# Second expert biases added per tile on VectorE, stream stored by group, Gelu table loaded ahead

**Profile.** How to read it: one execution, slowest core, us unless ns; L and a number is a source line. 1 busy time by engine, 2 the same in 40 slices (tenths; PEclk the granted TensorE clock), 3 DMA queues, 4 the chain that set the end, 5 groups by cost and what they waited for, 6 DMA issues and landing times.

```text
span 718.9 us, 13701 instructions
## 1 busy us (share of the span) xinstructions
PE 563.7 (78%) x4135; PEld 399.1 (56%) x4136; DVE 451.2 (63%) x1194; ACT 309.9 (43%) x645; POOL 263.5 (37%) x275
## 2 busy tenths in 40 slices
PE   4867784698599688998847145789999999999990
PEld 3755143253366455575625143577777777877760
DVE  4698599644676398268696838636555656555550
ACT  2666685275743233335544413034434343434330
POOL 2252533110310146006357273214544454565421
PEclk9879557588799979999859555589999999999996
DMA  8600800000000029806987889802232322222324
GB/s 269 219 1 1 117 1 0 1 0 1 0 1 1 0 33 195 125 1 64 155 120 100 89 136 118 190 17 47 46 46 45 44 44 44 44 44 44 44 31 131
DMA packets 48019, 46.99 MB, mean 65 GB/s; under 512 B 6022, under 2 KB 42090, under 8 KB 47947
## 3 DMA queue, kind: packets, MB, share of 16 engines
q0 software_dynamic: 33216, 31.36, 32.5%
q1 hardware_dynamic: 14763, 15.12, 6.7%
HBM read 49.66 MB, written 11.47 MB: 85 GB/s over the span
## 4 chain that ended last, share of the span: by engine, by line
PE 56%; DVE 20%; ACT 7%; issue 4%; DVEq 4%; DMA 3%; POOL 2%; ACTq 1%; SPq 0%; POOLq 0%
PE ps L2236 15%; PE ps L1770 13%; PE ps L2244 9%; PE ps L2246 5%; PE ps L2021 3%; DVE stats L1172 2%; DVE EWS L1324 2%; PE ps L1957 2%; DVE EWS L1326 2%; DVE EWS L1315 1%; POOL EWS L608 1%; DVE acc L1412 1%; PE ps L2220 1%; DMA split_rows<-EWS 1%; PE ps L1953 1%
## 5 line engine op out<-in xcount | busy, mean ns | idle before, releaser
L2236 PE MATMUL ps<-xT,EWS 128*128 128x128 bf16 x1872 | 159.2, 223 | 5.6 <-DVE xT L1681 4.3
L2236 PEld LDWEIGHTS ps<-xT,EWS 128*128 x1872 | 132.5, 99 | 43.1 <-issue 8.0
L1151 ACT ACTIVATE hid<-ps,expert_b 128x128 f32<-128x128 f32 x312 | 84.6, 382 | 109.7 <-PE ps L2236 109.6
L2244 PE MATMUL ps<-EWS,hid 128*128 x312 | 118.5, 382 | 2.0 <-DVE hid L1700 1.6
L772 POOL DMA_INDIRECT sum_rows<-rows_out,dst_now x39 | 69.9, 1794 | 113.6 <-DVE src_now L1691 79.8
L2246 PE MATMUL ps<-EWS,hid 128*128 x312 | 85.5, 274 | 0.0
L1681 DVE COPY xT<-ps 128x512 bf16<-128x512 bf16 x39 | 16.5, 423 | 78.3 <-PE ps L2220 78.3
L594 POOL TENSOR_SCALAR rstd<-moments 128x4 f32<-128x4 f32 x28 | 11.6, 413 | 119.3 <-DVEq L1176 119.0
L763 POOL DMA_INDIRECT rows_in<-split_rows,src_now x39 | 41.3, 1058 | 33.2 <-DVE src_now L1691 22.6
L1700 DVE TENSOR_TENSOR hid<-hid 128x1024 bf16<-128x1024 f32 x39 | 48.0, 1230 | 3.9 <-issue 1.4
L649 POOL TENSOR_SCALAR EWS<-EWS 128x1024 bf16<-128x1024 f32 x16 | 17.5, 1095 | 83.6 <-ACT EWS L939 75.9
(11 more groups left out here) (275 smaller groups left out, 1120.6 us busy)
## 6 DMA issues: line engine op xcount, KB each, us to landing
EWS<-in_L_ffn_W_dram POOLq DMA_DIRECT2D x64, 256.0 KB, 9.1
res<-in_x_dram SPq DMA_DIRECT2D x4, 512.0 KB, 7.9
res<-EWS POOLq DMA_DIRECT2D x4, 512.0 KB, 9.7
acc<-f2b_s POOLq DMA_DIRECT2D x4, 512.0 KB, 8.0
split_rows<-EWS SPq DMA_DIRECT2D x4, 512.0 KB, 9.0
sum_rows<-res SPq DMA_DIRECT2D x4, 512.0 KB, 4.4
EWS<-in_L_ffn_w_dram SPq DMA_DIRECT2D x1, 1024.0 KB, 9.1
stage_in<-in_L_ffn_w_dram SPq DMA_DIRECT2D x1, 1024.0 KB, 11.2
```

What stands on the lines that cost most here:

```text
L1151: last = act.activation(hid[:, v, m * P:(m + 1) * P], bank(2 + 2 * v + m // 4)[:, (m % 4) * P:(m % 4 + 1) * P], ACT.Gelu_apprx_tanh, bias= ...
L2236: last = pe.matmul(dst, lhsT, rhs, start=(n == 0), stop=(n == len(terms) - 1))
L2244: pe.matmul(at, hid16[:, v, 0, m, :], expert_w2_at(EWS, e, m, 2, DC, H, D), start=(m == 0), stop=False)
```

**Starting point.**

| what | value |
|---|---|
| time, median of 3 runs | 718.22 us (714.3 to 720.2) |
| the profiled execution: its time, its span | 720.6 us, 718.9 us |
| PE busy | 563.7 us (78%) |
| DVE busy | 451.2 us (63%) |
| ACT busy | 309.9 us (43%) |
| POOL busy | 263.5 us (37%) |
| granted TensorE clock, mean | 0.846 |
| chain that ended last | PE 56%, DVE 20%, ACT 7%, issue 4%, DVEq 4%, DMA 3%, POOL 2% |

**Computes.**

```python
def _L1_ffn_ref(x, Wg, bg, W1, b1, W2, b2):
    gate_scores = softmax(x @ Wg + bg)
    topk_scores, topk_idx = top_k(gate_scores, 2)
    topk_scores = topk_scores / (sum(topk_scores) + 1e-08)
    combine_w = einsum('bsk,bske->bse', topk_scores, one_hot(topk_idx, 8))
    output = zeros_like(x)
    for e in range(8):
        h = gelu(x @ W1[e] + b1[e])
        y = h @ W2[e] + b2[e]          # b2[e]: the second bias of expert e
        output = output + y * combine_w[..., e:e + 1]
    return output
...
x = x + tanh(g_xattn[1]) * _L1_xattn_ref(_layernorm(x), ctx, ...)
x = x + tanh(g_ffn[1]) * _L1_ffn_ref(_layernorm(x), ...)
```

**Patch.** The second biases of all experts are broadcast to every partition early, into a buffer that is free by then. In the expert loop VectorE starts each tile's output rows with the expert's second bias times the row weight, then adds both halves of the product. The transposes, products and additions of the second biases leave the routing. The stream is stored by group as soon as it is final, `stage_end` no longer waits for the split rows' store (GpSimd does, ahead of the last expert's loads), a Gelu of one column stands ahead of the loop on ScalarE, and GpSimd's order of roots, bias additions and loads in the last batch is another.

```diff
@@ sync @@
+            sp.wait_ge(su_tern, 2)
+            vec(stage_in[:].rearrange("p a n -> p (a n)"), e2b.rearrange("e d -> (e d)"), in_b2)
...
+            def store_base(b, g):
+                sp.wait_ge(d_n4, GB * b + g + 1)
+                t = TB * b + G * g
+                sp.dma_start(sum_tiles[:, t:t + G, :], res[:, t:t + G, :]).then_inc(base_stored, 16)
+
             for b in range(B):
                 for g in range(GB):
                     store_split(b, g)
-            sp.wait_ge(d_stored, 16 * GB * B)
+                for g in range(GB):
+                    store_base(b, g)
             stage_end(sp, END_3)
             sp.wait_ge(r_combine, 1)
             sp.dma_start(split_rows[:, D:RW].rearrange("(t p) n -> p t n", p=P), combine[:]
                          ).then_inc(gates_stored, 16)
-            for n in range(NT // 4):
-                sp.wait_ge(r_b2_in, n + 1)
-                sp.dma_start(sum_tiles[:, 4 * n:4 * n + 4, :], res[:, 4 * n:4 * n + 4, :]).then_inc(base_stored, 16)
@@ gpsimd, last batch @@
                         for n in range(EARLY, E - 1):
                             load_high(n)
-                        d_rsqrt(y, 0, 1)
-                        add_bias(y, 0)
-                        d_rsqrt(y, 1, 1)
-                        add_bias(y, 1)
-                        load_low(11, EARLY * EBLK)
+                        for g in range(GB):
+                            d_rsqrt(y, g, 1)
+                        load_low(11, 17)
+                        for g in range(GB):
+                            add_bias(y, g)
+                        d_rsqrt(y, 0, 2)
+                        load_low(17, EARLY * EBLK)
+                        d_rsqrt(y, 1, 2)
+                        load_low(EARLY * EBLK, EARLY * EBLK + 2)
...
-            load_low(EARLY * EBLK, EARLY * EBLK + LATE)
+            load_low(EARLY * EBLK + 2, EARLY * EBLK + LATE)
...
+            pool.wait_ge(d_stored, 16 * GB * B)
             load_high(E - 1)
             load_low((E - 1) * EBLK, E * EBLK)
@@ scalar @@
-            act.wait_ge(r_cT_psum, 1)
-            for n in range(NT // 4):
-                last = act.activation(combineT[:, 4 * n:4 * n + 4, :].rearrange("e t p -> e (t p)"),
-                                      ps[0:E, 4 + n, :], ACT.Copy)
-            last.then_inc(r_cT, 1)
             negate((E - 1) * EBLK, E * EBLK)
+
+            act.activation(unread[:], zero_col[:], ACT.Gelu_apprx_tanh)
@@ vector, take_y @@
                 u = j[1] % U
-                dve.wait_ge(m_y_psum, j[0] + 1)
+                e = dve.value_load(tile_expert[0:1, bass.ds(j[0], 1)], min_val=0, max_val=E - 1)
                 if stored is not None:
                     dve.wait_ge(m_out[u], 16 * stored)
                 dve.tensor_copy(dst_now[:, u:u + 1], dst_row[:, bass.ds(j[0], 1)])
                 y, w = bank(1 + 6 * (j[1] % 2)), row_weight[:, j[1] % WR:j[1] % WR + 1]
-                dve.tensor_scalar(rows_out[:, u, :], y[:, 0:D], w, None, ALU.mult)
-                dve.drain()
-                dve.scalar_tensor_tensor(rows_out[:, u, :], y[:, D:2 * D], w, rows_out[:, u, :], ALU.mult, ALU.add
-                                         ).then_inc(m_y, 1)
+                dve.tensor_scalar(rows_out[:, u, :], second_bias[:, bass.ds(e, 1), :].rearrange("p o d -> p (o d)"),
+                                  w, None, ALU.mult)
+                dve.drain()
+                dve.wait_ge(m_y_psum, j[0] + 1)
+                for part in range(2):
+                    last = dve.scalar_tensor_tensor(rows_out[:, u, :], y[:, part * D:(part + 1) * D], w,
+                                                    rows_out[:, u, :], ALU.mult, ALU.add)
+                    if part == 0:
+                        dve.drain()
+                last.then_inc(m_y, 1)
...
+            dve.wait_ge(in_b2, 16)
@@ vector, routing @@
-            for n in range(NT // 4):
-                dve.wait_ge(r_b2, n + 1)
-                for h in range(2):
-                    t = 4 * n + 2 * h
-                    r = res[:, t:t + 2, :].rearrange("p j d -> p (j d)")
-                    last = dve.tensor_tensor(r, bank(B2_BANKS[n] + h), r, ALU.add)
-                last.then_inc(r_b2_in, 1)
@@ tensor @@
-            pe.wait_ge(r_combine, 1)
-            for t in range(NT):
-                last = pe.transpose(ps[0:E, 4 + t // 4, (t % 4) * P:(t % 4 + 1) * P], combine[:, t, :], ident[:])
-            last.then_inc(r_cT_psum, 1)
-            pe.wait_ge(r_cT, 1)
-
-            def second_biases(n):
-                for j in range(4):
-                    last = pe.matmul(bank(B2_BANKS[n] + j // 2)[:, (j % 2) * D:(j % 2 + 1) * D],
-                                     combineT[:, 4 * n + j, :], e2b_s[:], start=True, stop=True)
-                last.then_inc(r_b2, 1)
-
-            second_biases(0)
-            second_biases(1)
...
-            second_biases(2)
-            pe.wait_ge(r_b2_in, 1)
-            second_biases(3)
...
             pe.wait_ge(r_expert, 1)
-            pe.wait_ge(r_b2_in, 4)
-            pe.wait_ge(low_in, 16 * EBLK * E)
             tile_in((0, 0), 0)
             tile_in((1, 1), 0)
+            pe.wait_ge(low_in, 16 * EBLK * E)
```

More of the change, by code:

```diff
@@ L110, in gated_blocks_kernel @@
         bg_s = keep("bg_s", [P, E])
-        e2b_s = keep("e2b_s", [E, D])
         zero_col = keep("zero_col", [P, 1])
@@ L199, in gated_blocks_kernel @@
         w2_s = stage_in[:]
+        second_bias = stage_in[:].rearrange("p a n -> p (a n)").rearrange("p (e d) -> p e d", e=E)
         hT = hT_v.rearrange("p (g c n) -> p g c n", g=NG, c=DC)
@@ L287, in gated_blocks_kernel @@
         combine = sb5("combine", [P, NT, E])
-        combineT = sb5("combineT", [E, NT, P])
+        unread = sb5("unread", [P, 1])
         strictly_lower = sb5("strictly_lower", [P, P])
@@ L333, in gated_blocks_kernel @@
         in_vec, in_vec2, in_late = sem("in_vec"), sem("in_vec2"), sem("in_late")
+        in_b2 = sem("in_b2")
         HIGH_SETS = ((0, 1), (2, 3), (4,), (5, 6), (7,))
@@ L373, in gated_blocks_kernel @@
                              "r_code", "r_expert"))
-        r_shift, r_combine, r_cT_psum, r_cT, r_b2, r_b2_in = (sem(n) for n in (
-            "r_shift", "r_combine", "r_cT_psum", "r_cT", "r_b2", "r_b2_in"))
+        r_shift, r_combine = sem("r_shift"), sem("r_combine")
         r_packed = sem("r_packed")
@@ L470, in rows4 @@
             return ap.unsqueeze(1).to_broadcast([P, G, ap.shape[-1]])
-        B2_BANKS = (4, 6, 0, 4)
         LATE = (E - 1 - EARLY) * EBLK
@@ L533, in _ @@
                 mat(dst[:], src, in_late)
-            sp.dma_start(e2b_s[:], e2b).then_inc(in_late, 16)
             for dst, src in ((f2b_s, f2b), (gamma_s, gamma), (beta_s, beta), (bg_s, bg)):
@@ L724, in _ @@
                             add_bias(y, g)
-                    for g in range(GB):
-                        d_rsqrt(y, g, 2)
                     if not last_turn:
+                        for g in range(GB):
+                            d_rsqrt(y, g, 2)
                         load_low(0, 4)
@@ L778, in _ @@
                 gather(j, j % U)
-            pool.wait_ge(base_stored, 16 * (NT // 4))
+            pool.wait_ge(base_stored, 16 * GB * B)
             scatter(0, 0, None)
@@ L1368, in _ @@
             a_inverses(TB + G, G)
-            dve.wait_ge(in_late, 16 * 8)
+            dve.wait_ge(in_late, 16 * 7)
             def c_attended(b, i):
@@ L1991, in _ @@
             second_layer(TB - 1)
-            pe.wait_ge(in_late, 16 * 8)
+            pe.wait_ge(in_late, 16 * 7)
             def c_queries(b, g):
```

**Effect.** Change in run time: +0.91%.

The changed kernel took 724.75 us (721.75 to 727.5, 10 runs) against 718.66 us (714.3 to 720.2, 10 runs): ratio 1.0091, 95% interval 1.0066 to 1.0117. A later set of runs gave 1.0068 (1.0046 to 1.0091). So it is slower by some 0.7 to 0.9%, 5.5 to 6.1 us by the medians. The profiled executions differ by less, 723.4 us (span 721.7) against 720.6 us (span 718.9). A second trace of the changed kernel had a span of 725.5 us: single executions move by a few microseconds, so a microsecond between two traces is not by itself an effect of the change.

What follows compares the result with a forecast made beforehand. Bounds: ahead of the loop one serial chain through VectorE, GpSimd and DMA; in it TensorE. Terms: -4.7 + 5 - 2.5 - 1.3 = -3.5, given as from 718.2 to 714.5 us, range 706 to 723.

Steps and rivals of the forecast that it cites:

- the size of that loss: End of the second batch's attention block: bias additions behind six low loads make the chain some 5 us later.
- land near 395 to 397 us: First bias addition on GpSimd: six loads end near 386.8, then 8.0 us to land, and more behind a full queue.
- unsized "more": First bias addition's DMA: extra landing time behind a full queue, on top of 8.0 us, with no size given.
- VectorE's old wait for GpSimd: End of the attention block: second residual starts some ten microseconds late; using up this wait leaves the chain 5 us later.
- 4.67 us wait for the stored rows: Before the routing: GpSimd alone now waits for the stored stream, so about 4.7 us leave VectorE's chain.
- From the routing's start to the first expert product: Routing: second-bias products and additions go, the second tile's gather then ends last; an estimated 2.5 us gained.
- The Gelu table load: Start of the expert loop: one table load of 1.28 us leaves the chain, counted as 1.3 us gained.
- VectorE's addition: Expert loop: a register load and one 256-element operation, some 1.2 us per tile, against 2.0 us idle per tile.
- TensorE's pace: Expert loop: TensorE is the limit and its pace should hold; 734 us if VectorE's addition is 2.5 us per tile.

Runs made afterwards that it cites:

- GpSimd's old order: The changed kernel with GpSimd's order of roots, bias additions and low loads as before the change, all else changed: 716.79 us, ratio 0.9962.

**Why the prediction was wrong.**

The forecast was 714.5 us, in a range of 706 to 723; the kernel took 724.75 us, slower by 0.9%.

**Main cause.** GpSimd now issues six low loads ahead of the two bias additions. The additions' DMAs landed behind the loads, VectorE waited 14.88 us for the first, and the residual came 12.6 us late. Moving only those two additions ahead of the loads, in the changed kernel, gave 708.82 us, 1.4% under the kernel before; the new order alone, put into the kernel before, cost 1.9% (733.85 us). It is not the only loss: with VectorE's per-tile work in the loop as before the change, and the late additions kept, the kernel took 720.68 us, as long as the kernel before (ratio 0.9999). The additions' place is the larger of the two: 16 us between the medians against 4 (up to 6.6 by the ratios).

**The step that failed: the size of that loss.** The prediction saw that the additions would queue behind the loads and land near 395 to 397 us; the residual was added at 397.90. That agreement is partly luck: the first addition was issued at 382.44 and not 386.8, and took 15.4 us to land, of which only 8.0 and an unsized "more" stood in the prediction. It then held that the chain would use up VectorE's old wait for GpSimd (4.27 us) and be only about 5 us later: a loss of 5. The chain was 11.2 us late by the last logits, so only 1.4 of the 12.6 us came back. The old wait had overlapped work that now stands behind the late residual: VectorE makes group 1's leaky ReLU after it in its own order, so TensorE's product of group 1 moved from 392.56 to 404.11, and group 1's residual waited for that product. The product itself took 5.41 us instead of 3.72. TensorE had been idle for 13.9 us ahead of it (2.2 before), and its granted clock was 0.50, the lower level of 1.2 GHz, from 404.1 to 407 us and 1.00 (2.4 GHz) from 408; in the kernel before it was 1.00 throughout that product. And VectorE's four normalisations of the last group took 2.19 us instead of 1.38; they took 2.19 too with the additions moved ahead of the loads and 1.38 with GpSimd's old order, so this goes with the split of the loads and not with the late residual.

**Steps that held.** Of the 4.67 us wait for the stored rows ahead of the routing 0.25 us was left. From the routing's start to the first expert product 36.7 us became 33.6, 3.1 us less where 2.5 were forecast. The Gelu table load, 1.28 us, now runs before it is needed; from first product to first Gelu 6.7 us became 4.6, of which 0.9 us is a shorter first product. The prediction counted one table load; the kernel before had five more in the loop, at 507.09, 543.35, 578.53, 613.64 and 648.75 us, and the changed kernel has none there. With the per-tile work as before and without those five, the loop was 224.1 us from the third tile's first product to TensorE's last, 225.1 before: by these traces they had cost it some 1.0 us at most. In the changed kernel it was 224.5 us, so the loop didn't become longer: VectorE's addition fits, with 55.1/39 = 1.4 us of slack left per tile. It took 0.6 us of the slack per tile, where 1.2 was estimated. The prediction's own terms add up to 714.7 us and not 714.5.

**What was not forecast: the end of the loop.** The prediction kept TensorE's pace in view but not GpSimd's scatters, which wait for one another. Their issue grew from 1.79 to 2.35 us, and after TensorE's last product the output copy came 9.9 us later in one trace of the changed kernel and 8.75 in the other, instead of 7.9. With the per-tile work as before (second biases left out) this tail was 8.0 us, and the kernel 5 to 6.6 us faster than the changed one by the ratios. The traces show 0.7 to 1.9 us of that, in the tail; where the rest lies stays open. With the register load alone left out the kernel took 722.43 us, some 2.5 us less, with scatters and tail still long: so the load has a cost of its own, which no stage of the traces shows.

**The whole sum.** By the traces: +12.6 for the late residual, -1.4 recovered, -4.4 at the meeting of the engines, -3.1 in the routing, -2.1 in the first tiles, -0.6 in the loop, +1.9 in the tail: +2.9 us between the two profiled executions, 5.5 to 6.1 us between the medians of many. The trace of the changed kernel used here reached this stage 1.1 us earlier than that of the kernel before; another one reached it 1.2 us later and is 5.8 us longer from there to the output copy, so this one shows less than the medians. With the loss at the forecast 5 us and not 11.2, the sum of this trace would have been -3.3 us, close to the forecast, and the medians about level: an estimate from these numbers.

**The order in the queue.** The Trainium skill (DMA: Bandwidth & Descriptors, section "Two DMAs through the same engine are not ordered") says that descriptors of one queue start in order on a DMA engine but are pipelined. The trace agrees with the order of starts: the addition reached VectorE 15.4 us after its issue with six loads ahead of it, and in the kernel with the two additions moved ahead of the loads VectorE no longer waited for them, only 2.16 us for TensorE.

**What to carry to other kernels.**

Ask of each DMA on a queue what waits for it, and put the one that the serial chain waits for ahead of bulk loads that are needed later; long loads are better split into the idle gaps between short tasks than put in one block ahead of any of them. When a step becomes late, don't subtract the old idle time behind it until you have checked, in each engine's program order, which work filled that time and whether it now waits for the late step. And a tuned loop has a second limit besides the busiest engine: the serial scatters here grew without slowing TensorE, and showed only in the tail.

**What the runs showed of the hardware.**

A scatter's issue on GpSimd takes 1.55 to 1.64 us, unless it starts 0.05 us or more into VectorE's subtraction of two SBUF operands (the low half of the hidden layer): then it ended 1.42 to 1.52 us after the subtraction did, in every such case of the four traces counted below. In the changed kernel:

```profile
559.21 1.23 DVE L1706 TENSOR_TENSOR hid<-hid 128x1024 bf16<-128x1024 f32 x1
559.38 2.52 POOL L781 DMA_INDIRECT sum_rows<-rows_out,dst_now  x1 [2.15 <-DVE src_now L1697]
```

and before, with the scatter first:

```profile
568.74 1.59 POOL L772 DMA_INDIRECT sum_rows<-rows_out,dst_now  x1 [2.56 <-DVE src_now L1691]
568.83 1.23 DVE L1700 TENSOR_TENSOR hid<-hid 128x1024 bf16<-128x1024 f32 x1
```

In the first pair the subtraction ends at 560.44 and the scatter at 561.90, 1.46 us later; in the second the scatter takes 1.59 us though the subtraction runs beside it. Those that start with the subtraction, at most 0.02 us into it, take 1.59 us as well. Scatters that started inside it were 9 of 39 before, 18 of 39 with the per-tile work put back, 37 of 39 in the changed kernel and 36 of 39 without its register load: the longer mean is mostly a matter of when scatters start, and needs no slower work of their own. The Trainium skill (SBUF — State Buffer, section "SBUF: two separate sides") describes a port pair shared by VectorE and GpSimd as an exclusive lock, which an operation with two SBUF inputs can hold against a GpSimd operation that reads SBUF, and which goes to whichever starts first. The four traces agree in the scatter's timing; that it is this lock was not tested apart. The other side of it does not show in the second pair: the subtraction starts second and takes the same 1.23 us.

A register load on VectorE cost it 0.49 to 0.61 us of standing still in the two tiles read (561.62 to 562.23 us, for one); without it that gap is gone. Over all tiles VectorE's idle time ahead of the xT copy was 76.8 us without the load and 55.1 with it, 0.6 us per tile.
